# Raw x turned on TensorE with centred weights, and one mask block of each batch made by GpSimd

## The diff under test

x is turned as it lands, in pieces of 2, 2, 2, 2, 4 and 4 tiles, without being normalised. The mean is taken out through the weights: each column of W_seq loses its mean over the inputs (ScalarE sums the rows of the transposed weights, ScalarE and GpSimd add the negative mean), so a row's mean drops out of the product. The inverse root of each token is multiplied in later, into the scores (`by_token`) and into the factors of the values (`val_B`, `val_D`). W_seq itself is no longer loaded: TensorE turns the centred transposed weights. Score rows take two passes instead of three (high and low weights side by side, added by the product with `twice`), the score columns come from small products, and the largest score from the columns. TensorE also runs 52 products of the identity that nothing reads (`run_idle`) between the turns. In the attention, one block of every batch that VectorE made is made by GpSimd (`own_block`), and the two `combine` steps that GpSimd did are done by VectorE.

```diff
+            def variances(i, a, b):
+
                 settle()
-                for t in ts:
+                for t in range(a, b):
                     step(nc.vector.bn_aggr(mv0[:, t, :], bst0[:, t, :]))
                 settle()
-                qs = slice(QT * q, QT * (q + 1))
-                SU_VAR[q] = step(nc.vector.tensor_scalar(rs0[:, 0, qs], mv0[:, qs, 1], EPS, None, ALU.add))
-
-            def normalise_first():
-                dve.wait_ge(su_pow, 1)
-                for t in range(QT):
-                    nc.vector.tensor_scalar(xall[:, t, :], xall[:, t, :], mv0[:, t, 0:1], rs0[:, 1, t:t + 1],
-                                            ALU.subtract, ALU.mult).then_inc(xnorm_ok, 1)
...
+            def inverse_root(powers, a, b):
+
+                dve.wait_ge(su_pow, powers)
+                v, y, t_, r = (rs0[:, i, a:b] for i in range(4))
+                step(nc.vector.tensor_tensor(t_, y, y, ALU.mult))
+                settle()
+                step(nc.vector.scalar_tensor_tensor(t_, t_, -0.5, v, ALU.mult, ALU.mult))
+                settle()
+                step(nc.vector.scalar_tensor_tensor(r, t_, 1.5, y, ALU.add, ALU.mult))
+                settle()
+
...
+            def weight_lows():
+
+                for k in range(KT):
+                    dve.wait_ge(ws_hi_ok, k + 1)
+                    nc.vector.tensor_tensor(ws_lo[:, k, :], bank[4 + k][:], ws_hi[:, k, :].bitcast(F32),
+                                            ALU.subtract).then_inc(ws_lo_ok, 1)
+
+            def by_token(ts, n):
+
+                return rs0[:, 3, ts].unsqueeze(2).broadcast_to([P, ts.stop - ts.start, n])
+
...
             def columns():
 
+                cols = bank[0][:].rearrange("p (t s) -> p t s", t=NT)
+                dve.wait_ge(cols_ready, 1)
+                step(nc.vector.tensor_tensor(s2[:], cols[:, :, 0:H], by_token(slice(0, NT), H), ALU.mult))
                 settle()
-                step(nc.vector.reduce_max(gmax[:], gmax4[:], axis=AX.X))
+                SU_MOST[0] = step(nc.vector.tensor_reduce(most_here[:], s2[:].rearrange("p t h -> p h t"), axis=AX.X, op=ALU.max))
+                step(nc.vector.tensor_scalar(s2_neg[:], s2[:], -1.0, None, ALU.mult))
+                dve.wait_ge(most_turned, 1)
+                step(nc.vector.reduce_max(gmax[:], bank[1][0:H, 0:P], axis=AX.X))
                 settle()
                 SU_DIAG[0] = step(nc.vector.tensor_scalar(gdiag[:], ident[0:H, 0:H], gmax[:, 0:1], None, ALU.mult))
                 dve.wait_ge(g_bc_ready, 1)
...
+            def value_factors():
+
+                for i, f in enumerate((val_B, val_D)):
+                    dve.wait_ge(exp_ok, i + 1)
+                    nc.vector.tensor_tensor(f[:], den[:, i], by_token(slice(0, NT), H), ALU.mult).then_inc(val_ok, 1)
...
-                for k in range(BJ - CMP[n], BJ):
+                for k in range(BJ - CMP[n] + 1, BJ):
                     nc.vector.tensor_scalar(mask[:, n % RING, k, :].bitcast(U8), s1_bc[:, h % S1_RING, :],
                                             s2_neg[:, BJ * b + k, h:h + 1], float(ONE8),
                                             ALU.is_gt, ALU.mult).then_inc(cmp_ready, 1)
-                dve.wait_ge(cmp_ready, sum(CMP[:n + 1]))
+                if CMP[n] > 1:
+                    dve.wait_ge(cmp_ready, sum(CMP[:n + 1]) - (n + 1))
+                dve.wait_ge(cmp_pool, n + 1)
                 m = V32(mask[:, n % RING])
                 nc.vector.tensor_tensor(m, m, V32(adj[:, BJ * b:BJ * (b + 1), :]), ALU.bitwise_and).then_inc(mask_ready, 1)
...
-            statistics(0)
-            statistics(1)
-            normalise_first()
-            statistics(2)
-            lows(0)
+            SU_TWICE[0] = step(nc.vector.tensor_tensor(twice[:], ident[0:4 * H, 0:2 * H], ident[0:4 * H, 2 * H:4 * H], ALU.add))
+            statistics(0, 4)
+            lows(0, 4)
+            statistics(4, 6)
+            lows(4, 6)
+            variances(0, 0, 4)
+            statistics(6, 8)
+            lows(6, 8)
+            inverse_root(1, 0, 4)
+            statistics(8, 10)
+            lows(8, 12)
+            statistics(10, 12)
             score_weights()
-            statistics(3)
-            lows(1)
-            lows(2)
-
-            dve.wait_ge(w_in, 16)
-            nc.vector.tensor_copy(ws_hi[:], w_seq[:]).then_inc(ws_hi_ok, 1)
-            lows(3)
-            dve.wait_ge(ws_hi_ok, 1)
-            nc.vector.tensor_tensor(ws_lo[:], w_seq[:], ws_hi[:].bitcast(F32), ALU.subtract).then_inc(ws_lo_ok, 1)
-            largest(0)
-            largest(1)
-            largest(2)
-            largest(3)
+            variances(1, 4, 12)
+            weight_lows()
+            lows(12, 16)
+            own_scores()
+            statistics(12, 16)
+            variances(2, 12, 16)
+            inverse_root(3, 4, 16)
             columns()
-
+            value_factors()
+
+            dve.wait_ge(s1_out, 16)
             uv_make(0)
...
+            load_x(0)
             load_x(1)
+            load_x(2)
             sp.dma_start(w_seqT[:], W_seqT.rearrange("(g p) n -> p g n", p=P)).then_inc(wT_in, 16)
-            load_x(2)
             load_x(3)
-            sp.dma_start(w_seq[:], W_seq.rearrange("(k p) n -> p k n", p=P)).then_inc(w_in, 16)
+            load_x(4)
+            load_x(5)
...
-            sp.wait_ge(rows_kept, 1)
-            sp.dma_start(s1_rows, s21T[H:2 * H, 0:R]).then_inc(s1_out, 16)
+            sp.wait_ge(s1T_ok, 1)
+            sp.dma_start(s1_rows, s1T[:]).then_inc(s1_out, 16)
...
-            def inverse_root(q):
-
-                qs = slice(QT * q, QT * (q + 1))
-                v, y, t_, b = (rs0[:, i, qs] for i in range(4))
-                pool.wait_ge(su_dve, SU_VAR[q])
-                steps = ((y, v, minus_half[:], ALU.pow), (t_, y, y, ALU.mult), (t_, t_, v, ALU.mult),
-                         (t_, t_, minus_half[:], ALU.mult), (t_, t_, three_half[:], ALU.add), (y, y, t_, ALU.mult),
-                         (b, mv0[:, qs, 0], minus_one[:], ALU.mult), (b, b, y, ALU.mult))
-                for i, (o, in0, in1, op) in enumerate(steps):
-                    nc.gpsimd.tensor_tensor(o, in0, in1, op).then_inc(newton, 1)
-                    pool.wait_ge(newton, N_ALL * q + i + 1)
-                pool.sem_inc(su_pow, 1)
-
-            for q in range(NQ):
-                inverse_root(q)
+            def power(i, a, b):
+
+                pool.wait_ge(su_dve, SU_VAR[i])
+                nc.gpsimd.tensor_tensor(rs0[:, 1, a:b], rs0[:, 0, a:b], minus_half[:, a:b], ALU.pow).then_inc(su_pow, 1)
+
...
-            def combine(g):
-
-                n = C_POOL * (g - 1)
...
+            def own_block(n):
+
+                h, b = n // NB, n % NB
+                k = BJ - CMP[n]
+                if b == 0:
+                    pool.wait_ge(s1_in[h % S1_RING], 16 * (h // S1_RING + 1))
+                if n >= RING:
+                    pool.wait_ge(batch_done, n - RING + 1)
+                nc.gpsimd.tensor_scalar(mask[:, n % RING, k, :].bitcast(U8), s1_bc[:, h % S1_RING, :],
+                                        s2_neg[:, BJ * b + k, h:h + 1], float(ONE8),
+                                        ALU.is_gt, ALU.mult).then_inc(cmp_pool, 1)
...
+                if n >= LEAD:
+                    own_block(n - LEAD)
+            for n in range(UPH - LEAD, SLOTS):
+                own_block(n)
...
-            for g in range(1, NG - 1):
-                combine(g)
...
-            def normalise(q):
-                act.wait_ge(su_pow, q + 1)
-                for t in range(QT * q, QT * (q + 1)):
-                    nc.scalar.activation(xall[:, t, :], xall[:, t, :], ACT.Identity, scale=rs0[:, 1, t:t + 1],
-                                         bias=rs0[:, 3, t:t + 1]).then_inc(xnorm_ok, 1)
...
+            def centre_weights():
+
+                act.wait_ge(wT_in, 16)
+                for g in range(NG):
+                    if g >= 2:
+                        act.wait_ge(wT_step, g - 1)
+                    nc.scalar.activation(bank[(4, 6)[g % 2]][:], w_seqT[:, g, :], ACT.Identity, scale=-1.0 / D,
+                                         accum_out=wT_less[:, g:g + 1]).then_inc(wT_step, 1)
+                for g in range(NG // 2, NG):
+                    act.wait_ge(wT_step, g + 1)
+                    nc.scalar.activation(w_seqT[:, g, :], w_seqT[:, g, :], ACT.Identity,
+                                         bias=wT_less[:, g:g + 1]).then_inc(wT_act, 1)
...
-            highs(0)
-            for q in range(1, NQ):
-                normalise(q)
-                if q == NQ - 1:
-                    keep_rows(0)
-                highs(q)
-            for c in range(1, NQ):
-                keep_rows(c)
-
+            highs(0, 6)
+            centre_weights()
+            highs(6, 12)
+            weight_highs()
+            highs(12, 16)
+            keep_rows(0)
+            keep_rows(1)
+            act.wait_ge(own_turned, 1)
```

(152 more changed lines are left out.)

155 lines of the change are left out of this document (82 added, 73 removed).

## What the kernel has to compute

```python
def layernorm(x, eps=1e-05):
    m = jnp.mean(x, -1, keepdims=True); v = jnp.var(x, -1, keepdims=True)
    return (x - m) / jnp.sqrt(v + eps)

def gnn(x, adj, W_seq, a1, a2, W_out, b_out):           # x [2048, 512], 16 heads of 32
    seq = (x @ W_seq).reshape(N, H, DH)
    score1 = jnp.einsum('nhd,d->hn', seq, a1)
    score2 = jnp.einsum('nhd,d->hn', seq, a2)
    scores = leaky_relu(score1[:, :, None] + score2[:, None, :], 0.2)
    scores = scores + (1.0 - adj)[None, :, :] * -65500.0
    attn = softmax(scores, axis=-1)
    hidden = jnp.einsum('hij,jhd->ihd', attn, seq).reshape(N, D_IN)
    return elu(hidden @ W_out + b_out)

def ffn(x, Wg, W1, W2, W3):                             # 8 experts, 1024 hidden, the best 2 by token
    gating = ...                                        # softmax over the two best scores of x @ Wg.T
    hidden = silu(einsum('bsd,ehd->bseh', x, W1)) * einsum('bsd,ehd->bseh', x, W2)
    return einsum('bse,bsed->bsd', gating, einsum('bseh,edh->bsed', hidden, W3))

x = x + gnn(layernorm(x), adj, W_seq, a1, a2, W_out, b_out)
out = x + ffn(layernorm(x), Wg, W1, W2, W3)
```

## Baseline

| | before |
|---|---|
| time, median of 3 (lowest to highest) | 384.98 us (384.56 to 385.83) |
| the profiled execution | 386.31 us; span of its slowest core 384.5, of the others 374.0 to 383.3 |
| busy over the span | PE 91%, DVE 85%, ACT 68%, POOL 15% |
| last group of lows ends; first uv_make starts | 39.96 us; 50.03 us |
| 50 to 80 us: busy DVE, PE, POOL; granted clock | 29.69, 25.88, 13.89; 0.98 |
| 80 to 140 us | 58.70, 54.42, 1.94; 0.80 |
| 140 to 181 us (the last mask product) | 39.07, 39.64, 6.45; 0.81 |
| 245 to 275, 275 to 384 us: granted clock | 0.96, 0.99 |
| uv_rest (L557) on VectorE with GpSimd idle | 1.23 us |
| GpSimd add of 128x256 f32 (L1027) | 0.908 us |

### Profiler output for the unedited kernel

One profiled execution on the slowest core, in us unless ns is written; L12 is line 12 of the kernel. 1 busy time (PEld: TensorE's weight loads), 2 busy tenths in 40 slices (PEclk: granted clock), 3 DMA queues, 4 the chain that ended last, 5 costly groups with the idle time before them and its releaser, 6 DMA issues.

```text
span 384.5 us, 5874 instructions; the slowest of 8 cores (374.0 to 384.5 us)
## 1 busy us (share of the span) xinstructions
PE 349.0 (91%) x2063; PEld 286.2 (74%) x2063; DVE 328.2 (85%) x603; ACT 260.7 (68%) x472; POOL 56.9 (15%) x89
## 2 busy tenths in 40 slices
PE   0499999839999879999989899999999999999994
PEld 0496799838899658886745688888888888887782
DVE  3677789999999999999878799869989988998862
ACT  1259286878787688889258376848787876888741
POOL 1526024530000002020410920000000000000000
PEclk9999999969888888888888888899999999999999
DMA  7944600001100013840452579996999998999901
GB/s 205 300 153 23 75 3 2 0 2 27 15 14 15 14 15 87 234 175 0 149 180 83 165 240 299 314 296 172 310 330 300 316 301 282 312 311 316 330 4 61
DMA packets 18644, 61.81 MB, mean 161 GB/s; under 512 B 4257, under 2 KB 6321, under 8 KB 18610
## 3 DMA queue, kind: packets, MB, share of 16 engines
q1 hardware_dynamic: 16498, 60.86, 50.7%
q0 software_dynamic: 2112, 0.52, 2.4%
HBM read 62.41 MB, written 0.54 MB: 164 GB/s over the span
## 4 chain that ended last, share of the span: by engine, by line
PE 41%; DVE 34%; DMA 14%; issue 5%; ACT 4%; POOL 1%; SPq 0%; DVEq 0%; POOLq 0%
DMA w_raw<-ffn_w 12%; PE bank L1309 8%; PE bank L1259 6%; PE bank L1260 6%; PE bank L1261 6%; DVE up_lo L636 5%; DVE uvf L534 4%; DVE uvr L557 4%; PE bank L1324 3%; DVE mask L572 3%; DVE dn_lo L639 3%; PE bank L1517 3%; DVE uv L564 3%; DMA xall<-x 2%; DVE mask L577 2%
## 5 line engine op out<-in xcount | busy, mean ns | idle before, releaser
L636 DVE TENSOR_TENSOR up_lo<-w_raw,up_hi 128x1024 fp32r<-128x1024 f32 x62 | 78.2, 1264 | 12.9 <-ACT up_hi L1102 12.4
L1102 ACT CAST up_hi<-w_raw 128x1024 fp32r<-128x1024 f32 x64 | 67.5, 1055 | 24.2 <-DMA w_raw<-ffn_w 21.7
L1086 ACT ACTIVATE mask<-s_bc,s_big 128x256 fp8e5<-128x256 f32 x160 | 67.9, 499 | 11.5 <-PE bank L1309 11.4
L1309 PE MATMUL bank<-uv,mask 128*128 128x198 bf16 x512 | 62.9, 278 | 11.1 <-DVE mask L577 8.1
L1309 PEld LDWEIGHTS bank<-uv,mask 128*128 128x128 fp8e5 x512 | 52.8, 109 | 23.8 <-issue 8.5
L1259 PE MATMUL bank<-up_hi,Xe_hi 128*128 128x512 f32 x128 | 52.6, 411 | 2.0 <-DVE Xe_lo L751 1.2
L1261 PE MATMUL bank<-up_hi,Xe_lo 128*128 128x512 f32 x128 | 51.5, 402 | 0.0
L1260 PE MATMUL bank<-up_lo,Xe_hi 128*128 128x512 f32 x128 | 51.5, 402 | 0.0
L1103 ACT CAST dn_hi<-w_raw 128x512 fp32r<-128x512 f32 x64 | 39.8, 622 | 0.0
L639 DVE TENSOR_TENSOR dn_lo<-w_raw,dn_hi 128x512 fp32r<-128x512 f32 x56 | 38.3, 683 | 0.0
L1285 PE MATMUL bank<-ws_hi,xT_hi 128*128 128x256 f32 x128 | 37.8, 295 | 0.0
(11 more groups left out here) (197 smaller groups left out, 670.9 us busy)
## 6 DMA issues: line engine op xcount, KB each, us to landing
w_raw<-ffn_w SPq DMA_DIRECT2D x64, 768.0 KB, 6.7
xall<-x SPq DMA_DIRECT2D x3, 1024.0 KB, 14.5
s_bc<-s_rows SPq DMA_DIRECT2D x16, 128.0 KB, 3.6
xall<-x SPq DMA_DIRECT2D x2, 512.0 KB, 5.4
w_seqT<-W_seqT SPq DMA_DIRECT2D x1, 1024.0 KB, 11.6
w_seq<-W_seq SPq DMA_DIRECT2D x1, 1024.0 KB, 18.1
w_out<-W_out SPq DMA_DIRECT2D x1, 1024.0 KB
adj<-adjT POOLq DMA_DIRECT2D x4, 128.0 KB, 7.5
```

Of the source, the lines that this page charges most:

```text
L636: nc.vector.tensor_tensor(ul, raw_at(u)[:, 0:WUP], uh.bitcast(F32), ALU.subtract).then_inc(up_lo_ok, 1)
L1086: last = nc.scalar.activation(mask[:, n % RING, k, :], s1_bc[:, h % S1_RING, :], ACT.Relu, scale=BIG, bias=s2_big[:, BJ * b + k, h:h + 1], ...
L1102: nc.scalar.copy(uh, raw_at(u)[:, 0:WUP]).then_inc(up_hi_ok, 1)
L1309: last = mm(bank[h % 2][:, t * PARTS * Q2:(t + 1) * PARTS * Q2], mask[:, n % RING, k, t * P:(t + 1) * P], uv[:, j, h, :], start=(j == 0 an ...
```

## Forecast, written ahead of the run

The prediction took a layer-norm wait chain to bound the kernel before about 50 us, VectorE to about 140 us, then TensorE; setup 6 plus attention 4 gave 10 us, 385 to 375 us, range 367 to 382.

## Measured

Faster: a run takes 1.5% less time than it did.

| | before | after |
|---|---|---|
| time, median (lowest to highest) | 384.73 us (382.96 to 385.83, 6 runs) | 379.38 us (377.52 to 379.71, 6 runs) |
| ratio | | 0.9852, 95% interval 0.982 to 0.9884 |
| the profiled execution; its slowest core | 386.31; 384.5 us | 379.34; 377.6 us |
| busy over the span: PE, DVE, ACT, POOL | 91, 85, 68, 15% | 92, 84, 68, 34% |

A forecast was written before the change was run, and what follows sets the result against it.

The forecast's parts named there:

- Setup: 6 us expected: Before the first uv_make: turning raw x as it lands was to bring that start from 50.03 to near 44 us.
- the last lows: VectorE's last low parts of x in the setup: forecast to end near 32 us instead of 39.96.
- the chain from there to the first uv_make: Score rows, their copies and the maximum, after the last lows: 10 us as before, with some 2 us more of small steps.
- Attention: 4 us expected: Mask stage: some 8 us of VectorE time remain after costs, counted as 4 us because TensorE idles only 11.1 us there.
- GpSimd's block at 0.7 us: Attention masks: each of the 64 blocks moved to GpSimd was to take perhaps 0.7 us.
- 18 us and not 23: Attention: moving 64 of 96 VectorE compares of 363 ns to GpSimd was to save 23 us of VectorE work.
- The disturbance: Attention: GpSimd blocks slow overlapping two-operand VectorE instructions, a third of the blocks affected, returning about 12 us.
- The clock: After about 140 us: TensorE was taken to be full at a granted clock of 0.81.
- a bound on the gain: Attention: TensorE idles only 11.1 us before its mask products, 8.1 of it on masks, which limits the gain.
- The expert stage: After the attention: claimed untouched, simply beginning earlier, with no term of its own in the sum.

## Looking back

### Why the prediction came out near, and which steps of it failed

**The main cause.** The time fell from 384.73 to 379.38 us because GpSimd's 64 mask blocks relieve VectorE in the attention: with the blocks alone on the old setup (and the two combines back on VectorE, as in the change) the kernel took 379.76 us (0.9863 of before), with the new setup alone 383.47 us (0.9963), against 0.9852 for both. From the start of the first AND to that of the last the kernel went from 103.91 to 96.08 us. Stage times here and below are means over the cores of one execution; of the one before they take cores 2 to 5, as its other four ran at a granted clock of 0.81 from about 90 to 250 us.

**Setup: 6 us expected, 0.4 found.** The forecast said that the raw turn would let the last lows end near 32 us, and that the chain from there to the first uv_make would take its 10 us as before, plus 2. The first half came true: the lows end at 32.95 us on average instead of 39.39. The second half is the step that failed: from the lows to uv_make it took 16.1 us instead of 10.1, on every core 15.9 or more. So the first uv_make came at 49.05 us instead of 49.48, and not earlier at all against the 49.02 of all eight cores of before. The forecast let VectorE carry the setup. TensorE carries it: from 15 to 50 us it is busy 32.7 to 33.6 of 35 us after (34.0 to 35.0 before), VectorE only 21.0 to 24.2. Before, two of the four groups of score rows were done ahead of the last turn and a third by the time the last lows ended; in the new order all four, and the columns by products, come behind the last turn, and VectorE waits 5.24 us for the last columns. With half of the score rows left out, the same chain took 12.2 us on a core whose clock held, 3.9 less for 3.7 us of products. But with two groups of rows moved ahead of the turning of the weights the lows ended 6.0 us later, as VectorE idled 6.64 us for the highs of the turned weights, and the chain behind them shortened by 1.2 only: the start came 4.8 us later. A forecast of the chain behind the lows had to ask which of TensorE's work had so far run beside them.

**Attention: 4 us expected, 5.6 found, less 1.5 in the units ahead.** The steps inside were sized less well than the sum. The forecast took GpSimd's block at 0.7 us; it costs 1.17 us in the median, 1.31 in the mean. VectorE's compares fell from 34.0 to 15.8 us of busy time, 18 us and not 23, as the 32 that were left went from 382 to 495 ns; the AND went from 477 to 518 ns. The Trainium skill, "GPSIMD Engine Reference", section "Engine selection", puts one-input work on GpSimd at roughly line rate; here the same 128x256 compare took 1.17 us on GpSimd and 0.35 us in the median on VectorE before, and the measurement decides. Ahead of the attention, 1.5 us are lost: GpSimd makes its first blocks between the low parts of the values, and the first AND waits for them (32.08 us from the first uv_make instead of 30.57; 32.03 with the blocks alone, 30.62 without).

**The disturbance.** That GpSimd slows VectorE was forecast from one pair of instructions, at about 12 us in all. An estimate from the mean times before and after (32 compares and 64 ANDs as above, 16 uv_rest from 1408 to 1520 ns, 8 low parts on VectorE from 1228 to 1298 ns) gives some 9 us. It shows unevenly: in the trace after, of 48 ANDs that lie wholly inside one GpSimd block 27 take 0.41 to 0.43 us, as alone, and 20 take 0.57 to 0.62, with a mean of 0.50 over the 48; uv_make, which reads PSUM, takes 0.68 us either way. The Trainium skill, "SBUF — State Buffer", section "SBUF: two separate sides", describes the port pair of the two engines as an exclusive lock that a VectorE instruction with two SBUF inputs waits for until GpSimd's instruction has ended. By that rule the ANDs under a block of 1.17 us would wait for what is left of it; more than half show no wait at all, so here the trace agrees only in that uv_make is untouched (GpSimd's spans are rough).

**The clock.** The forecast said that TensorE is full at 0.81 behind 140 us, and took a bound on the gain from the same page, that of core 7: the 11.1 us that TensorE idled there before its mask products. Core 2 of the same execution ran 140 to 181 us at 0.99, with VectorE busy 39.77 of 41 us and TensorE 38.90, and there TensorE idled 15.9 us before its mask products, against 10.6 after. The bound was read from the wrong core. Nor does the attention of core 7 end at 181 us: its last mask product ends at 193.2.

**The expert stage: "untouched, simply begins earlier", but 2.1 us longer in the profiled execution.** From the last mask product to the end it took 191.9 us instead of 189.8. That the blocks did this is not shown: it took 190.1 us with the blocks alone on the old setup, 191.4 with the new setup alone, where GpSimd makes no block, and 189.4 with the whole change less the idle products; the cores of the one execution after lie between 189.6 and 195.2. What every core after shows is a collision. GpSimd's last block ends when the attention does, so its share of the first expert weights runs beside VectorE's: the last AND takes 1.37 us instead of 0.42, the first rest of VectorE's share 2.28 instead of 1.22. Before, GpSimd's share came earlier and lengthened an AND ahead of the last (1.39 us on core 2). With the last 16 blocks back on VectorE the first rest takes 1.22 us and ends 1.0 us earlier, counted from the first AND, and the kernel took 375.82 us, 3.6 less than the whole change, although the attention itself was as long (101.44 against 101.75 us). The other 2.6 us are not located: in its one profile the setup, which was not changed, was 0.9 us shorter, and the time from the end of the first rest until ScalarE takes the next weights is 4.2 to 5.9 us there and 4.4 to 7.1 in the whole change.

So 6 + 4 expected became, by stage on the mean core, 0.4 − 1.5 + 5.6 − 2.1 = 2.4 us from cores 2 to 5 of the one profile before to the cores after; the median time of the slowest core fell by 5.4. Most of the 3.0 us between the two comes from which execution and which cores are taken: over the executions on record in which every core's mean clock was 0.95 or more, the mean core went from 378.2 us (17 of before) to 374.6 (6 of after), 3.6 us, and the slowest core from 382.0 to 377.3, 4.6 us. The forecast of 375 us was 4.4 us too low: the setup's 6 us did not come. The attention's 4 us came out as 4.1 with the units ahead of it, and that is in part luck, as its block, its disturbance and its bound were each sized wrong.

**What stays open.** That the relay of the three engines sets the end of the setup is argued from the waits; no run that shortens all its parts was made, and in the run that moved the rows TensorE was granted 0.79 to 0.89 on seven cores from 34 to 50 us, where the change has 1.00. Why the granted clock fell on most cores when TensorE got less work in the setup is seen, not explained. What the two combines on VectorE cost or gave by themselves was not measured.

### What to carry to other kernels

When a start is made earlier, look at what ran beside the old wait: the work that it hid turns up behind the next one, and the gain is the difference between the two chains, not the earlier start. It is worth a try to let a helper engine end before the stage does: here its last pieces collided with the next stage, and giving back the last quarter of its blocks took 3.6 us off without shortening the stage they were in, though only 1.0 us of that is traced to the collision. Compare a stage behind the change over several kernels before a difference in it is given a cause. Before a bound is read from a profile, compare the granted clock of its core with that of the others.

### What the runs showed of the hardware

GpSimd took 1.17 us (median) for a 128x256 compare from f32 to uint8, 3.4 times VectorE's 0.35. Fifty-two products that nothing reads kept TensorE's granted clock in the setup at 0.84 to 1.00 from 13 to 34 us; without them five of eight cores were granted 0.51 to 0.59, and the first uv_make came 2.5 us later on average. In the one run with 16 products fewer in the score rows, five of eight cores were granted 0.53 to 0.90 from 33 to 50 us. On one core, of 48 ANDs inside one GpSimd block 27 took as long as alone, 0.41 to 0.43 us. In the execution profiled before, cores 0, 1, 6 and 7 were granted 0.81 from about 90 to 250 us while the other two of each die were not.
